# Box attention: inverse sums as three bf16 parts, spread by one bf16 product per head

**Profiler page.** The page is one execution under the profiler, slowest core; times in us unless marked ns, Lnnn a source line. Parts: engine busy times, 40 slices in busy tenths (PEclk is TensorE's granted clock), DMA queues, the critical chain, the costliest instruction groups (busy, mean ns, idle before and its releaser), DMA issues. The chain is left out here.

```text
span 724.0 us, 12110 instructions
## 1 busy us (share of the span) xinstructions
PE 599.7 (83%) x4776; PEld 413.8 (57%) x4781; DVE 422.6 (58%) x950; ACT 288.1 (40%) x455; POOL 43.5 (6%) x24
## 2 busy tenths in 40 slices
PE   3953577788789999996667999689999999999884
PEld 2641444555447777684444655447667767856753
DVE  3278787774537359427897762382653663663544
ACT  4212263455535588923373556404113203302212
POOL 0055000000000000007400000000000000000000
PEclk9995778999979999998799999898999999999997
DMA  5000000000082000420000000620130040050001
GB/s 184 0 1 0 1 1 1 1 1 2 2 255 99 1 1 0 157 116 1 0 1 2 1 1 2 184 77 1 29 59 1 17 71 1 2 86 1 2 1 29
DMA packets 24122, 25.20 MB, mean 35 GB/s; under 512 B 2500, under 2 KB 20580, under 8 KB 23780
## 3 DMA queue, kind: packets, MB, share of 16 engines
q1 hardware_dynamic: 24068, 24.44, 12.5%
HBM read 19.02 MB, written 5.41 MB: 34 GB/s over the span
## 5 line engine op out<-in xcount | busy, mean ns | idle before, releaser
L1350 PEld LDWEIGHTS ps<-w,hidden 128*128 128x128 f32 x512 | 65.9, 192 | 28.9 <-issue 24.4
L1339 PE MATMUL ps<-zT,w 128*128 128x512 f32 x128 | 67.1, 615 | 0.8 <-DMA w<-in_w 0.8
L1350 PE MATMUL ps<-w,hidden 128*128 128x128 f32 x512 | 66.4, 275 | 1.4 <-ACT hidden L1312 1.4
L1817 DVE SCALAR_TENSOR_TENSOR box_e<-ps,box_e 128x512 f32<-128x512 f32 x64 | 41.0, 685 | 45.3 <-PE ps L1691 45.0
L1764 ACT ACTIVATE box_e<-ps 128x1024 f32<-128x1024 f32 x32 | 32.8, 1025 | 67.1 <-PE ps L1675 66.7
L1312 ACT ACTIVATE hidden<-ps 128x512 f32<-128x512 f32 x64 | 36.5, 599 | 33.7 <-PE ps L1339 33.6
L913 ACT ACTIVATE cross_e<-ps 128x512 f32<-128x512 f32 x64 | 36.4, 594 | 31.5 <-PE ps L836 31.0
L1751 ACT ACTIVATE box_factors<-ps 128x512 f32<-128x512 f32 x16 | 9.6, 598 | 97.0 <-PE ps L1710 97.0
L992 DVE TENSOR_REDUCE cross_top<-ps 128x4 f32<-128x512 f32 x64 | 41.1, 688 | 11.3 <-PE ps L818 10.9
L913 ACT ACTIVATE rotary_e<-ps 128x512 f32<-128x512 f32 x64 | 36.3, 594 | 28.4 <-PE ps L836 26.6
L992 DVE TENSOR_REDUCE rotary_top<-ps 128x2 f32<-128x512 f32 x64 | 41.1, 687 | 10.6 <-PE ps L818 9.6
(11 more groups left out here) (267 smaller groups left out, 1128.2 us busy)
## 6 DMA issues: line engine op xcount, KB each, us to landing
pair_features<-box_feat SPq DMA_DIRECT2D x4, 1024.0 KB, 5.0
box_pairs<-pair_features SPq DMA_DIRECT2D x64, 64.0 KB
w<-in_w SPq DMA_DIRECT2D x8, 256.0 KB, 6.3
box_rows<-in_box_rows SPq DMA_DIRECT2D x1, 2048.0 KB, 9.5
wide<-in_wide SPq DMA_DIRECT2D x4, 512.0 KB, 5.7
w<-in_w SPq DMA_DIRECT2D x1, 1536.0 KB, 9.6
box_pairs<-size_waves SPq DMA_DIRECT2D x16, 80.0 KB
weights<-in_weights SPq DMA_DIRECT2D x1, 972.0 KB, 7.2
```

What stands on the lines that cost most here:

```text
L1339: pe.matmul(k.ps[:, 4 + i % 4, :], w1[:, e, tile(c)], k.zT[:, half(part)], start=True, stop=True).then_inc(hidden_ready, 1)
L1350: mm = pe.matmul(k.ps[:, 2 * (e % 2) + t // 4, tile(t % 4)], h[:, e % 2, c, tile(t)], w2[:, e, c, :], start=(c == 0), stop=(c == FC - 1))
L1817: ins_ = dve.scalar_tensor_tensor(out=part, in0=k.ps[:, G_BANK + 2 * (n % 2) + r, :] .rearrange("p (h q) -> p h q", h=H), scalar=1e-6, in1 ...
```

**Starting point.**

| what | measured |
|---|---|
| median of 3 runs | 725.78 us |
| profiled execution, its own time | 725.83 us |
| span of its trace | 724.0 us |
| TensorE busy, whole span | 599.7 us (83%) |
| VectorE busy, whole span | 422.6 us (58%) |
| ScalarE busy, whole span | 288.1 us (40%) |
| mean granted TensorE clock | 0.933 |
| R products, line 1710, f32, 128 of them | 16.4 us busy |
| four bf16 products of 64x256, line 1675 | 0.39 us |
| successive bf16 products of 128x256, lines 834 and 836 | 0.11 us apart |
| D in the last round, line 1699 | 684.43 to 689.78 us of the span |
| norm of the next phase on VectorE in the last round | 691.52 to 695.12 us |

**Computes.**

```python
a = jnp.einsum('bhqd,bhkd->bhqk', q, k) / jnp.sqrt(jnp.float32(D_K))       # 16 heads of 64
mn = jax.nn.softmax(jnp.log(jnp.clip(g, 1e-06, None)) + a, axis=-1)        # g: gate of the boxes
out = jnp.einsum('bhqk,bhkd->bqhd', mn, v).reshape(b, nq, H * D_V)
return out @ Wo.T + bo
```

**Patch.** D leaves each head's sums in eight equal rows of the accumulator (16 heads, 128 rows). After the reciprocal VectorE splits the f32 result into three bf16 parts, each taken from the remainder of the one before, and puts part 0, 1 and 2 into different ones of these equal rows of one bf16 tile, by multiplying with columns of zeros and ones and adding. The spread matrix is bf16 and has ones in the three rows of each head, so that one bf16 product per head sums the three parts. The matrix is loaded as 128x19 f32 ahead of the other loads and widened by one ScalarE operation. In the plan the multiply by the factors becomes an item F of its own; P0 and P1 go ahead of R0.

```diff
@@ -1481,7 +1481,7 @@
             if late:
                 plan.append(late.pop(0))
         sc = [("S", b, i, j) for i in range(KB) for j in range(4)] if b < B else []
-        pv = [["D"], [], ["R0", "R1"], ["P0"], ["R2"], ["P1"], ["R3", "P2"], ["P3"]] if b else []
+        pv = [["D"], ["P0"], ["P1"], ["R0", "R1"], ["F0", "F1", "R2", "P2"], ["R3", "P3"], ["F2"], ["F3"]] if b else []
         while sc or pv:
             if sc:
                 plan.append(sc.pop(0))
@@ -1517,6 +1517,8 @@
     spread_loaded = k.sem("box_spread_loaded")
     den_ready = k.sem("box_den_ready")
     inverse_ready = k.sem("box_inverse_ready")
+    spread_made = k.sem("box_spread_made")
+    inverse_step = k.sem("box_inverse_step")
     spread_ready = k.sem("box_spread_ready")
     spread_copied = k.sem("box_spread_copied")
     pv_ready = k.sem("box_pv_ready")
@@ -1544,7 +1546,8 @@
         k2 = sb("box_k", [P, NC, S])
         v2 = sb("box_v", [P, 2, KB, H, DK])
         pick = sb("box_pick", [P, HQ, HS])
-        spread = sb("box_spread", [P, H, DK])
+        spread = sb("box_spread", [P, H, DK], BF16)
+        spread32 = sb("box_spread32", [P, H + 3])
         top = sb("box_top", [P, NT, H])
         rest = sb("box_top_rest", [P, 2, H])
         top3 = sb("box_top3", [P, KB, P], BF16)
@@ -1554,6 +1557,8 @@
         sums = sb("box_sums", [P, NQ, H * QG])
         attT = sb("box_attT", [P, NC, S])
         inverse = sb("box_inverse", [P, S])
+        inverse_part = sb("box_inverse_part", [P, 2, S], BF16)
+        inverse3 = sb("box_inverse3", [P, S], BF16)
         factors = sb("box_factors", [P, 2, 2, S])
         minus_half = sb("box_minus", [P, H, P], BF16)
         block = ctx.enter_context(nc.Block())
@@ -1564,9 +1569,9 @@
 
         @block.sync
         def _(sp):
+            sp.dma_start(spread32[:, :], ins["spread"]).then_inc(spread_loaded, 16)
             for name, ready in (("wk2", wk_loaded), ("wq2", wq_loaded), ("wv2", wv_loaded), ("wo2", wo_loaded)):
                 sp.dma_start(wide[:, WIDE_AT[name]], ins["wide"][:, WIDE_AT[name]]).then_inc(ready, 16)
-            sp.dma_start(spread[:, :, :].rearrange("p h c -> p (h c)"), ins["spread"]).then_inc(spread_loaded, 16)
             for r in range(2):
                 sp.dma_start(sums[DK * r:DK * r + RPAIR, :, :], ins["wg_rows"].unsqueeze(1).broadcast_to([RPAIR, NQ, H * QG]))\
                   .then_inc(sums_loaded, 16)
@@ -1634,7 +1639,7 @@
                 elif item == ("X", 0, 0, 0):
                     pe.wait_ge(minus_ready, 1)
                 elif item == ("R", 0, 0):
-                    pe.wait_ge(spread_loaded, 16)
+                    pe.wait_ge(spread_made, 1)
                 elif item == ("O", 0, 0):
                     pe.wait_ge(wo_loaded, 16)
                 if kind in SLOT_USERS:
@@ -1708,7 +1713,7 @@
                     for c in (2 * item[2], 2 * item[2] + 1):
                         for side in range(2):
                             mm = pe.matmul(k.ps[DK * side:DK * side + DK, G_BANK + 1 - n % 2, c % 2 * S:c % 2 * S + S],
-                                           spread[:, 2 * c + side, :], inverse[:, :], start=True, stop=True,
+                                           spread[:, 2 * c + side, :], inverse3[:, :], start=True, stop=True,
                                            skip_group_check=True)
                     mm.then_inc(spread_ready, 1)
                 elif kind == "P":
@@ -1737,6 +1742,9 @@
             act.activation(minus_half[:, :, :], k.const[:, CONST_AT["minus_half"]].unsqueeze(2).broadcast_to([P, H, P]),
                            ACT.Copy).then_inc(minus_ready, 1)
             norm_z_scalar(act, k, s, 0)
+            act.wait_ge(spread_loaded, 16)
+            act.activation(spread[:, :, :], spread32[:, 0:H].unsqueeze(2).broadcast_to([P, H, DK]), ACT.Copy)\
+               .then_inc(spread_made, 1)
             for item in plan:
                 kind, b = item[:2]
                 if item == ("Q", 0, 0):
@@ -1822,9 +1830,23 @@
                     dve.wait_ge(den_ready, b + 1)
                     if b >= 1:
                         dve.wait_ge(spread_ready, NR * b)
-                    dve.reciprocal(inverse[:, :], k.ps[:, G_BANK, 0:S]).then_inc(inverse_ready, 1)
-                elif kind == "P":
-                    n = pv_at[item]
+                    part = Link(dve, inverse_step, 7 * b)
+                    part(dve.reciprocal(inverse[:, :], k.ps[:, G_BANK, 0:S]))
+                    for i in range(3):
+                        if i < 2:
+                            part(dve.tensor_copy(inverse_part[:, i, :], inverse[:, :]))
+                            part(dve.tensor_tensor(inverse[:, :], inverse[:, :], inverse_part[:, i, :], ALU.subtract))
+                        if i == 0:
+                            part(dve.tensor_scalar(inverse3[:, :], inverse_part[:, 0, :], spread32[:, H:H + 1], None, ALU.mult))
+                        elif i == 1:
+                            part(dve.scalar_tensor_tensor(out=inverse3[:, :], in0=inverse_part[:, 1, :],
+                                                          scalar=spread32[:, H + 1:H + 2], in1=inverse3[:, :],
+                                                          op0=ALU.mult, op1=ALU.add))
+                        else:
+                            dve.scalar_tensor_tensor(out=inverse3[:, :], in0=inverse[:, :], scalar=spread32[:, H + 2:H + 3],
+                                                     in1=inverse3[:, :], op0=ALU.mult, op1=ALU.add).then_inc(inverse_ready, 1)
+                elif kind == "F":
+                    n = pv_at[("P", *item[1:])]
                     dve.wait_ge(pv_ready, n + 1)
                     dve.wait_ge(spread_copied, n + 1)
                     c = slice(2 * item[2], 2 * item[2] + 2)
@@ -1872,11 +1894,13 @@
     for f, col in enumerate((0, 1, 4, 5)):
         for q in range(QG):
             wg_rows[f, q, :, q] = wg[:, col]
-    spread = np.zeros((P, H, DK), np.float32)
+    spread = np.zeros((G, HS // HQ, HQ, H + 3), np.float32)
     for head in range(H):
-        spread[HS * (head % G) + head // G, head, :] = 1.0
+        spread[head % G, 0:3, head // G, head] = 1.0
+    for part in range(3):
+        spread[:, part, :, H + part] = 1.0
     return {
-        "spread": spread.reshape(P, H * DK),
+        "spread": spread.reshape(P, H + 3),
         "boxes": boxes, "box_rows": np.ascontiguousarray(boxes.T), "box5": box5,
         "box_ends": np.ascontiguousarray(np.tile(ends, (FORMS, 1, 1))), "box_phase": box_phase,
         "wg_rows": wg_rows.reshape(RPAIR, H * QG),
```

**After the run.** The edit cost 1.9% of the run time.

The changed kernel takes 738.49 us (median of 4 runs, 736.88 to 740.56) against 725.89 us (median of 4 runs). The quotient of these two medians is 1.0174; the ratio taken over the runs is 1.0189, with a 95% interval of 1.0156 to 1.0223. It is slower by 1.7 to 1.9%.

A forecast was written before the change was run, and what follows sets the result against it. The prediction took TensorE to bound the three middle rounds, with slack on VectorE. It summed 725.8 + 8.6 (middle rounds) + 1 (last round) + 4 (clock falls) to about 739 us, range 731 to 747.

The forecast's parts named there:

- The two new waits of TensorE: Middle rounds: third value item waits about 1.5 us for the first multiply; transposes wait some 3 us for VectorE.
- The split hidden by the two value items put ahead: Middle rounds: VectorE's seven added operations behind the reciprocal, about 2.7 us, are hidden by two value items.
- The sum of the middle rounds: Three middle rounds: output product about 2.9 us later in each, net of the saved 2 us; +8.6 us.
- The saving on the spread products: Middle rounds: a factor item's eight f32 products, about 1.0 us, halve in bf16; four items save 2 us a round.
- The clock: Granted clock falls after TensorE idles, about 3 us a fall, expected in some rounds: +4 us.
- The last round: Last round: VectorE's norm stands between the chain and the first multiply, about +1 us.
- The rival: Follow-ups: VectorE's added operations make the loss; order alone about 724 us, parts alone 738 or more; no chance given.

**Why the prediction was right in its direction and sum, and wrong in four of its terms.**

The forecast was 739 us, in a range of 731 to 747 us, slower; measured were 738.49 us. The main cause is the order of the items, above all the place of the last value item (the product of e and v). TensorE bounds the middle rounds, in which it was busy 18.9 of 19.9 us before. The new order puts two waits into each: 1.68 us ahead of the third value item and 3.23 us, instead of 0.48, ahead of the transposes of the row maxima. With the new order alone, and no split of the inverse sums, the 3.23 us were the same, the other wait was 1.0 us, and the kernel was slower by the same 2% (ratio 1.0195). With the last value item alone moved back behind the last score item the 3.23 us fell to 1.16 and the loss to a ratio of 1.0064.

- **The two new waits of TensorE.** Forecast at about 1.5 and 3 us, from VectorE's operations in the order of the list; measured 1.68 and 3.23 us. This step held.
- **The split hidden by the two value items put ahead.** It held in the middle rounds: the seven operations took 2.9 us behind the reciprocal (588.86 to 591.76), forecast at 2.7, and no spread product waited there. With the three parts but the old order the spread products waited 2.9 to 3.0 us a round.
- **The sum of the middle rounds: it does not follow from its own terms.** The forecast went on with 2.9 us a round, 8.6 us in three. The terms that it names give less: waits of 1.5 and 3 us, of which 0.48 us was there before, less 2 us saved, are 2.0 us. Measured were 1.9 us a round, 5.7 us in three. So this step failed by its addition; the two errors of its terms, waits forecast 0.4 us too short and a saving 0.6 us too small, nearly cancel.
- **The saving on the spread products: mis-sized.** Forecast: half of 1.0 us an item, 2 us a round. In the trace an item's four bf16 products take 0.25 us to the next item's start, where the four f32 products took 0.91 (596.83 to 597.74), about a quarter. In the round's starts, the four items cover 3.81 us before (1.88, 1.02, 0.91) and about 1.2 after, 2.6 us saved. The forecast counted eight f32 products in an item, but these are eight instructions for four products: the 64 spread products of the kernel stand in the trace as 128 instructions in f32 and as 64 in bf16. So the number of instructions halved, and each took less time besides. By the Trainium skill's page "FP8 and Floating Point Precision", section "TensorE Precision Notes", true FP32 takes four passes through the array; the trace is near that, with 0.91 against 0.25 us, a factor of 3.6.
- **The clock: mis-sized.** Forecast: falls of about 3 us in some of the rounds, 4 us in all. For the first batch of the kernel before 3 us is about right: behind a wait of 2.36 us the granted clock was 0.50 from 490 to 496 us and 0.79 to 498, which is some 3 us lost, as an estimate from TensorE's busy time in these stretches. In the middle rounds a fall cost half of that, but each of them had one: the clock fell behind the transposes' wait in all three, and the stretches behind are 1.28, 1.60 and 1.58 us longer, 4.46 in all. It fell in the last round as well, which the forecast did not name: with dummy products, whose results nobody reads, in these waits the last round fell from 16.90 to 13.91 us, by 2.99. That is 7.45 us together. By the Trainium skill's page "TensorE: Matmul & The Clock Gate", section "HAM oscillation — how this bites in real kernels", waits for transfers throttled the clock again in a kernel measured there, and the products behind each started at the lower rate; the trace agrees for a wait on another engine, with a granted clock of 0.53 behind the 3.23 us wait, and the run with dummy products shows it by its reverse.
- **The last round: right in its waits, wrong in its price.** Forecast +1 us, because VectorE's norm stands between the split and the first multiply. The third value item did wait 2.78 us for it. Without the fall of the clock the round would be 0.6 us longer than before (13.91 against 13.35); with it, 3.55. Here VectorE's added work is the cause, not the order: with the order alone the round took 11.63 us, and with the three parts but the old order 15.38.

The sum by measured terms: 5.7 + 4.5 + 3.55 = 13.7 us. The forecast's 8.6 + 4 + 1 = 13.6 met it by luck: the overrated middle rounds made up for the underrated clock.

The rival, that VectorE's added operations are the cause, has a share. In the old order they cost 1.5% (ratio 1.0146), since spread products then wait 13.6 us in all; in the changed kernel they are hidden everywhere but in the last round. The two halves do not add up (12.2 us with the parts alone and 15.6 with the order alone, 13.7 together), because the new order hides the split, and the bf16 products shorten the rounds that the new order lengthens. So putting the old order back whole made the box attention only 1.6 us shorter than in the changed kernel (192.90 against 194.48); moving the one value item back made it 8.6 us shorter (185.90).

What stays open: a placement that removes the 1.68 us wait as well was not tried.

**What to carry to other kernels.**

When two engines walk one list, look at what the bounding engine has left to do at the moment when it asks for the other's last result: an item moved ahead to hide one chain (4.77 us of reciprocal and split) no longer covers another (3.23 us of reductions and split at the round's end). Price a new wait of TensorE with the halved clock behind it, which here added 7.45 us to waits that, less what the shorter products saved, cost 6.3. Before you credit a narrower type with half, look at how many instructions a product is in the trace and how far apart the starts are. And add a forecast's terms up again before you use their sum.

**What the runs showed of the hardware that was not expected.**

- Like rounds, with the same wait of 1.68 us ahead of the third value item, did not end alike. With the last value item moved back, the third value item took 3.63 us in one round and 1.95 in the two others of the same execution (granted clock 0.55 to 0.60 against 1.00). With the dummy products it was again one of three, and in the changed kernel itself none of three. What decides it is not shown.
- The reciprocal of 128x256 f32 on VectorE, out of the accumulators, took 1.76 us where a subtraction of the same size took 0.43, so the reciprocal alone is 37% of the 4.77 us from the last sum to the end of the split.
